# ScalarE rounds the first five weight chunks, POOL's share of the first phase is smaller, and TensorE's order at the seams changes

## The diff under test

ScalarE rounds the first five split chunks instead of three; VectorE still subtracts for three, POOL now subtracts for the other two without a DMA of its own. In the stream of the first phase the second value chunk and the second query-key chunk change places. POOL's share of the stream before the first seam ends at chunk 14 instead of 18, so it makes 11 low parts there, and the next phase's share grows by four. Context, biases and other small inputs are loaded behind the first phase's chunks, the layer-norm parameters ahead of all chunks, and the six whole chunks after split chunk 9 instead of 7. A memset of the keys goes behind the first root. At the ends of phases with fold units, the last unit (the last two ahead of the masked phase) goes behind the turning of the input. In cross-attention one query product and one output projection change their places. Ahead of the last two phases TensorE runs 15 products that nobody reads, and 5 such products at the kernel's start.

```diff
 PHASES = [("self", 0), ("cross", 0), ("ff", 0), ("self", 1), ("cross", 1), ("ff", 1), ("masked", 0),
           ("self", 2), ("cross", 2), ("ff", 2)]
 MASKED_PHASE = 6
+WARM_PRODUCTS = 5
+IDLE_PRODUCTS = {8: 15, 9: 15}
 EARLY_CONTEXT = MASKED_PHASE + 2
 FOLD_AFTER = {1: 0, 2: 1, 4: 2, 5: 3}
 FOLD_NAMES = ("MK", "MQ", "MV", "MO")
 CHUNKS_OF = {
-    "self": ["QK0", "V0", "V1", "QK1", "O0", "QK2", "QK3", "O1"],
+    "self": ["QK0", "V0", "QK1", "V1", "O0", "QK2", "QK3", "O1"],
     "cross": ["Q0", "O0", "Q1", "O1"],
     "ff": ["GA0", "GA1", "D0", "GA2", "GA3", "D1"],
     "masked": [],
...
     WHOLE_NAMES += [(_g, f"{FOLD_NAMES[FOLD_AFTER[_g]]}{_u}") for _u in range(MPAIRS)]
 WHOLE_NAMES += [(EARLY_CONTEXT, _n) for _n in CONTEXT]
-WHOLE_AFTER = {7: 6, 20: 1, 22: 2, 23: 1, 25: 1, 26: 3, 31: 4, 39: 3, 40: 1, 44: 3, 48: 3}
+WHOLE_AFTER = {9: 6, 20: 1, 22: 2, 23: 1, 25: 1, 26: 3, 31: 4, 39: 3, 40: 1, 44: 3, 48: 3}
 STREAM = []
 for _n, _name in enumerate(SPLIT_NAMES):
     STREAM.append(_name)
...
 NTH = {i: n for part in (WHOLE, SPLIT) for n, i in enumerate(part)}
 BY_VECTOR = SPLIT[0:3]
 BY_POOL = SPLIT[3:]
-SPLIT_BY = [18, 22, 27, 36, 40, 45, 48, 54, 54, 54]
+BY_SCALAR = SPLIT[0:5]
+SPLIT_BY = [14, 22, 27, 36, 40, 45, 48, 54, 54, 54]
 def rows_of(i):
...
     def pe_turn_x(pe, g):
         masked = PHASES[g][0] == "masked"
+        for _ in range(IDLE_PRODUCTS.get(g, 0)):
+            nc.tensor.matmul(bankM[:, 0:P], ident[:, :], ident[:, :], start=True, stop=True)
         source = X if masked else xhat
         for j in range(JT):
             if masked:
...
             pe.wait_ge(x_done, JT * g)
             cross_values(pe, g, 1)
         for p in range(PAIRS):
+            if p == 0:
+                query(3)
             turn(p)
-            if p + 3 < PAIRS:
+            if 0 < p and p + 3 < PAIRS:
                 query(p + 3)
             if p == PAIRS - 4:
                 scores(PAIRS - 2)
-            if 2 <= p != PAIRS - 2:
+            if 2 <= p < PAIRS - 2:
                 o_project(pe, s, g, r, p - 2)
             if p >= 1:
                 weigh(p - 1)
-            if p == PAIRS - 2:
+            if p >= PAIRS - 2:
                 o_project(pe, s, g, r, p - 2)
             if p + 2 < PAIRS - 2:
...
     def pe_fold(pe, g):
+        ahead = MPAIRS - 2 if g + 1 == MASKED_PHASE else MPAIRS - 1
         if g in FOLD_AFTER:
-            for u in range(1, MPAIRS):
+            for u in range(1, ahead):
                 fold_unit(pe, g, u)
         if g + 1 < len(PHASES):
             pe_turn_x(pe, g + 1)
+        if g in FOLD_AFTER:
+            for u in range(ahead, MPAIRS):
+                fold_unit(pe, g, u)
     def pe_ff(pe, g):
         s, r = S["ff"], PHASES[g][1]
...
             if half == 0:
                 act.wait_ge(*stage_arrival(i))
             part = slice(half * CHUNK // 2, (half + 1) * CHUNK // 2)
-            copy(high(i)[:, part], staged(i)[:, part]).then_inc(vector_high, 1)
+            copy(high(i)[:, part], staged(i)[:, part]).then_inc(scalar_high, 1)
     def act_hT_high(act, g):
         for k in range(KT):
...
         qk_copy(0)
         if g == 0:
-            act_split(act, BY_VECTOR[2])
+            act_split(act, BY_SCALAR[2])
         v_copy(0)
+        if g == 0:
+            act_split(act, BY_SCALAR[3])
+            act_split(act, BY_SCALAR[4])
         exps(0)
         qk_copy(1)
         exps(1)
...
         load_table()
         if folds:
             fold_copy(1)
-            fold_copy(2)
+            if g + 1 != MASKED_PHASE:
+                fold_copy(2)
         if g + 1 == MASKED_PHASE:
             act_x_copy(act, g + 1)
+            fold_copy(2)
         elif g + 1 < len(PHASES):
             act_hT_high(act, g + 1)
         if folds:
...
         act_k_copy(act, BLOCKS - 1, 0)
         act_cross_v(act, EARLY_CONTEXT, 0)
         act_cross_v(act, EARLY_CONTEXT, 1)
+        act_hT_high(act, g + 1)
         act_k_copy(act, BLOCKS - 1, 1)
-        act_hT_high(act, g + 1)
     def minus(o, a, high_):
...
     def dve_split(dve, i, halves_=range(2)):
         for half in halves_:
-            dve.wait_ge(vector_high, 2 * BY_VECTOR.index(i) + half + 1)
+            dve.wait_ge(scalar_high, 2 * BY_SCALAR.index(i) + half + 1)
             part = slice(half * CHUNK // 2, (half + 1) * CHUNK // 2)
             minus(low(i)[:, part], staged(i)[:, part], high(i)[:, part]).then_inc(vector_split, 1)
...
         def high_load(i):
-            n = BY_POOL.index(i)
+            n = NTH[i] - len(BY_SCALAR)
             pool.wait_ge(*stage_arrival(i))
             if NTH[i] >= NSLOT:
                 pool.wait_ge(*released(SPLIT[NTH[i] - NSLOT]))
...
             for later in (chunks[n:n + 3] if n == 0 else chunks[n + 2:n + 3]):
-                high_load(later)
-            nth = BY_POOL.index(i)
-            hold(pool, high_loaded[nth % NSTAGE], 16 * (nth // NSTAGE + 1))
+                if later not in BY_SCALAR:
+                    high_load(later)
+            if i in BY_SCALAR:
+                hold(pool, scalar_high, 2 * BY_SCALAR.index(i) + 2)
+            else:
+                nth = NTH[i] - len(BY_SCALAR)
+                hold(pool, high_loaded[nth % NSTAGE], 16 * (nth // NSTAGE + 1))
             nc.gpsimd.tensor_tensor(low(i), staged(i), high(i).bitcast(F32), ALU.subtract).then_inc(pool_split, 1)
         if len(chunks) <= 2:
             between()
...
         @block.sync
         def _(sp):
             sp.dma_start(X[:, 0, :], x_tiles[:, 0, :]).then_inc(x_loaded[0], 16)
+            sp.dma_start(lnT[:, :, :, :], ln_in).then_inc(ln_loaded, 16)
             for i in range(NCHUNKS):
                 if i in WHOLE:
                     if NTH[i] >= NWHOLE:
...
                     if NTH[i] >= NSTAGE:
                         sp.wait_ge(*split_of(SPLIT[NTH[i] - NSTAGE]))
                     sp.dma_start(staged(i), w_in[i, 0:rows_of(i), :]).then_inc(stage_loaded[NTH[i] % NSTAGE], 16)
-                if i == NSTAGE - 1:
+                if i == SPLIT[len(CHUNKS_OF["self"]) - 1]:
+                    sp.dma_start(ctx[:, :, 0:NKEY], ctx_in).then_inc(ctx_loaded, 16)
                     for n in range(2):
                         sp.dma_start(bias[:, n, :], bias_in[n:n + 1, :].partition_broadcast(P))\
                             .then_inc(bias_loaded[n], 16)
...
             nc.gpsimd.memset(ones32[:, :], 1.0)
             nc.gpsimd.memset(mask32[:, :, :], 0.0).then_inc(consts_made, 1)
             nc.gpsimd.memset(ctx[:, :, NKEY:KEYP], 0.0).then_inc(ctx_padded, 1)
-            nc.gpsimd.memset(kT[:, :, :, :], 0.0).then_inc(keys_zeroed, 1)
             pool.wait_ge(consts_made, 2)
             nc.gpsimd.affine_select(out=ident[:, :], in_=ident[:, :], compare_op=ALU.not_equal, fill=1.0, base=0,
                                     pattern=[[-1, P]], channel_multiplier=1).then_inc(consts_made, 1)
...
             for g, (kind, _) in enumerate(PHASES):
                 if kind != "masked":
                     pool_rsqrt(pool, g)
+                if g == 0:
+                    nc.gpsimd.memset(kT[:, :, :, :], 0.0).then_inc(keys_zeroed, 1)
                 pool_stream(pool, [i for i in BY_POOL if streamed <= NTH[i] < SPLIT_BY[g]], lambda: pool_between(pool, g))
                 streamed = SPLIT_BY[g]
                 if kind == "masked":
...
         @block.scalar
         def _(act):
             act.dma_start(X[:, 1, :], x_tiles[:, 1, :]).then_inc(x_loaded[1], 16)
-            act.dma_start(lnT[:, :, :, :], ln_in).then_inc(ln_loaded, 16)
-            act.dma_start(ctx[:, :, 0:NKEY], ctx_in).then_inc(ctx_loaded, 16)
             act.wait_ge(warm_made, 1)
             nc.scalar.activation(warm[:, 1:2], warm[:, 0:1], ACT.Exp)
-            act_split(act, BY_VECTOR[0])
+            act_split(act, BY_SCALAR[0])
             act.wait_ge(ln_loaded, 16)
             act_hT_high(act, 0)
-            act_split(act, BY_VECTOR[1])
+            act_split(act, BY_SCALAR[1])
             for g, (kind, _) in enumerate(PHASES):
                 ACTE[kind](act, g)
         @block.vector
         def _(dve):
             nc.vector.memset(warm[:, :], 0.0).then_inc(warm_made, 1)
+            nc.vector.memset(prob[:, 0, 0:SEQ], 0.0).then_inc(warm_made, 1)
             dve_stats(dve, 0, lambda j: (x_loaded[j], 16))
             dve_xhat(dve, 0)
             dve_split(dve, BY_VECTOR[0])
...
         @block.tensor
         def _(pe):
+            pe.wait_ge(warm_made, 2)
+            for _ in range(WARM_PRODUCTS):
+                nc.tensor.matmul(bankM[:, 0:SEQ], prob[:, 0, 0:P], prob[:, 0, 0:SEQ], start=True, stop=True)
             pe.wait_ge(consts_made, 3)
             pe_turn_x(pe, 0)
             for g, (kind, _) in enumerate(PHASES):
```

(2 more changed lines are left out.)

## What the kernel has to compute

```python
# blocks 0, 1 and, behind the masked layer, 2 (16 heads of 64; context of 77 keys, 192 wide)
x = attention(layernorm(x), layernorm(x)) @ wo + bo + x        # "self"
x = attention(layernorm(x), ctx) @ wo + bo + x                 # "cross"
p = layernorm(x) @ w1 + b1                                     # "ff", 256 -> 2 x 1024
x = (p_a * gelu(p_gate)) @ w2 + b2 + x
# between blocks 1 and 2: 8 heads of 256 over the same 77 keys, mask on the keys
x = layernorm(softmax(mask(x @ Wq @ (ctx @ Wk).T / 16)) @ (ctx @ Wv) @ Wo + x)   # "masked"
```

## Where the time went without the edit

| | before |
|---|---|
| time, median of 3 runs | 418.74 us (411.06 to 420.16) |
| the profiled execution, its own time | 417.12 us |
| its span, slowest core (range of the 8) | 415.2 us (406.8 to 415.2) |
| TensorE busy (weight loads) | 369.1 us, 89% (304.8 us) |
| VectorE, ScalarE, POOL busy | 225.2, 196.7, 168.5 us |
| mean granted TensorE clock of that core | 0.933 |
| moved by DMA | 69.66 MB, mean 168 GB/s |
| chain that ended last, by engine | TensorE 69%, DMA 11%, issue 6%, POOL 5%, ScalarE 5%, VectorE 4% |

### One profiled run, no edit

The page is one execution under the profiler, slowest core; times in us unless marked ns, Lnnn a source line. Parts: engine busy times, 40 slices in busy tenths (PEclk is TensorE's granted clock), DMA queues, the critical chain, the costliest instruction groups (busy, mean ns, idle before and its releaser), DMA issues.

```text
span 415.2 us, 7317 instructions; the slowest of 8 cores (406.8 to 415.2 us)
## 1 busy us (share of the span) xinstructions
PE 369.1 (89%) x2560; PEld 304.8 (73%) x2560; DVE 225.2 (54%) x522; ACT 196.7 (47%) x685; POOL 168.5 (41%) x132
## 2 busy tenths in 40 slices
PE   2959999099989999999999999999899996799597
PEld 1747777078879987777677789878677874677496
DVE  4536775046645335777557544224637776366543
ACT  3525663056534424666375434342346663465342
POOL 2144787902453926808310727842114163100100
PEclk9968999569999889999999999899999999699889
DMA  7999699994269799915582388794025020000000
GB/s 214 336 245 275 206 311 330 291 273 154 74 214 280 240 230 290 281 68 195 134 294 76 112 254 254 213 333 131 0 78 176 2 103 0 13 2 1 2 0 27
DMA packets 21207, 69.66 MB, mean 168 GB/s; under 512 B 2866, under 2 KB 4786, under 8 KB 21170
## 3 DMA queue, kind: packets, MB, share of 16 engines
q1 hardware_dynamic: 12322, 41.32, 35.9%
q0 software_dynamic: 7344, 26.74, 19.3%
q10 hardware_dynamic: 1504, 1.13, 1.2%
HBM read 42.18 MB, written 0.26 MB: 102 GB/s over the span
## 4 chain that ended last, share of the span: by engine, by line
PE 69%; DMA 11%; issue 6%; POOL 5%; ACT 5%; DVE 4%; DVEq 0%; SPq 0%; POOLq 0%; ACTq 0%
PE O_ps L323 7%; DMA stage<-w_in 6%; DMA W<-stage 5%; PE A L272 4%; PE T L402 4%; POOL W L1254 4%; PE A L279 4%; PE A L273 4%; PE Q L272 3%; PE Q L279 3%; PE S L497 3%; PE Q L273 3%; PE S L388 3%; PE T L556 2%; ACT S L872 2%
## 5 line engine op out<-in xcount | busy, mean ns | idle before, releaser
L1254 POOL TENSOR_TENSOR W<-stage,W 128x1024 fp32r<-128x1024 f32 x51 | 120.6, 2372 | 30.9 <-DMA W<-stage 30.4
L1243 POOL DMA_DIRECT2D W<-stage x51 | 28.8, 566 | 123.4 <-PE A L279 49.0
L272 PE MATMUL Q<-hTh,W 128*128 128x256 f32 x132 | 40.9, 335 | 9.1 <-POOL W L1254 4.5
L872 ACT ACTIVATE S<-S,negmax 128x77 f32<-128x77 f32 x104 | 31.1, 300 | 17.0 <-DVE negmax L1105 13.9
L272 PEld LDWEIGHTS Q<-hTh,W 128*128 128x128 f32 x132 | 27.7, 210 | 13.3 <-issue 5.9
L273 PE MATMUL Q<-hTh,W 128*128 128x256 f32 x132 | 36.4, 301 | 0.0
L1226 POOL TENSOR_TENSOR rstd<-veps,halves 128x2 f32<-128x2 f32 x10 | 7.2, 725 | 66.8 <-DVE veps L971 66.8
L782 ACT ACTIVATE S<-S,negmax 128x256 f32<-128x256 f32 x66 | 29.8, 455 | 8.2 <-DVE negmax L1043 8.2
L710 ACT ACTIVATE oTh<-O_ps 128x256 fp32r<-128x256 f32 x48 | 18.5, 386 | 30.2 <-PE O_ps L323 30.0
L710 ACT ACTIVATE probT<-T 128x512 f32<-128x512 f32 x24 | 14.4, 598 | 30.0 <-PE T L402 30.0
L272 PE MATMUL A<-W,oTh 128*128 128x256 f32 x96 | 27.2, 305 | 1.4 <-ACT oTh L710 1.4
(11 more groups left out here) (201 smaller groups left out, 980.0 us busy)
## 6 DMA issues: line engine op xcount, KB each, us to landing
stage<-w_in SPq DMA_DIRECT2D x54, 512.0 KB, 5.8
W<-stage POOLq DMA_DIRECT2D x51, 512.0 KB, 6.6
W<-w_in SPq DMA_DIRECT2D x20, 384.0 KB, 9.1
W<-w_in SPq DMA_DIRECT2D x8, 512.0 KB, 6.3
bias<-bias_in ACTq DMA_DIRECT2D x7, 128.0 KB, 8.1
bias<-bias_in SPq DMA_DIRECT2D x2, 128.0 KB, 10.8
mln<-mln_in SPq DMA_DIRECT2D x2, 128.0 KB, 9.3
out<-X SPq DMA_DIRECT2D x2, 128.0 KB, 1.8
```

Of the source, the lines that this page charges most:

```text
L272: nc.tensor.matmul(o, lhs[0], rhs[0], start=(n in starts), stop=False, skip_group_check=True)
L872: e = nc.scalar.activation(scores, scores, ACT.Exp, bias=negmax[:, u, i:i + 1], accum_out=sums[:, u, i:i + 1])
L1243: pool.dma_start(high(i), staged(i)).then_inc(high_loaded[n % NSTAGE], 16)
L1254: nc.gpsimd.tensor_tensor(low(i), staged(i), high(i).bitcast(F32), ALU.subtract).then_inc(pool_split, 1)
```

## Measured

Run time went down by 5.0%.

The kernel now takes 392.62 us (median of 4, 390.72 to 393.76), against 417.26 us (median of 4) for the kernel before in the same comparison. The ratio is 0.9501, with a 95% interval of 0.9442 to 0.956: 5.0% faster, which is 20.6 us (392.62 / 0.9501 is 413.2).

What follows compares the result with a forecast made beforehand. TensorE was taken to bound the kernel. Savings of 10.3 + 4 + 3 + 3 + 4 + 4, about 28 us, would turn the profiled 417.1 us into 389 us, with a range of 380 to 401.

Steps and rivals of the forecast that it cites:

- the clock behind the first seam: Stretch behind the first seam's wait, at a granted clock of 0.61: without the wait, an estimated 4 us back.
- the products ahead of the last two phases: Last two cross and feed-forward seams: waits stay, but the clock behind them (0.79, 0.80) should hold, about 2 us each.
- The wait of 10.3 us at the first seam: TensorE's wait for the normalised input: should go, as the root no longer stands behind four chunk subtractions; 10.3 us.
- The early wait of 4.5 us for a chunk: TensorE's one wait for POOL's chunk should go; the chunk changing places now waits for POOL, so 3 us counted.
- the lower clock behind it: Stretch behind the wait for POOL's chunk, at a granted clock of 0.55: without the wait, an estimated 3 us back.
- ScalarE's rounding as the reason for the early wait's end: The 4.5 us wait for a chunk from POOL should go because ScalarE rounds that chunk; 3 us counted.
- Warm-up products, fold units and moved products: Warm-up products, reordered fold units and products moved in cross-attention fill gaps under a microsecond: some 4 us together.
- The counter-case: POOL merely moves its delay: late first subtract, TensorE stalled at the start, four deferred chunks late next phase; near 412 us.

## Looking back

### Why the prediction was right, and where it was off

The prediction gave 389 us with a range of 380 to 401, as a sum of six savings of 28 us; the time is 392.6. The direction, the mechanism and the range held. The main cause is the one named first: POOL serves its stream in order, and the reciprocal root that the first seam needs stood behind four chunk subtractions that nobody needed yet. With the root ahead of these four chunks and nothing else changed, the kernel took 399.8 us instead of 413.4, ratio 0.9638; with all of the change but this, 406.3 us, ratio 0.9759; with all, 0.9501. The two parts add up to more than the whole (3.6% and 2.4% against 5.0%), by no more than their intervals allow. The traces do not put this excess at the first seam: there the two save 12.2 and 0.9 us in the mean of the cores, against 13.6 for the whole change.

That the forecast lies within 4 us of the measured time is in part luck. The 28 us were taken from 417.1 us, an execution some 4 us longer than the 413.4 that the kernel before took as a median of seven; it had stretches with a granted clock near 0.81 that the traces of the other kernels do not have. By the ratio the change saved 20.6 us, so the sum is more than a third too large. In the mean of the cores the first phase gave 13.2 us where 16.3 were counted, the clock behind the first seam 1.4 where 4 were counted, the products ahead of the last two phases about 3 of 4, and all the rest some 4.3 of 4.

- **The wait of 10.3 us at the first seam should go.** In the mean of the eight cores it did: from 12.1 to 1.3 us. On the slowest core 4.5 us of it stayed. TensorE reached the seam there at 67.3 us (71.80 less the wait of 4.50) instead of 72.7 (83.04 less 10.34); the root came at 70.6 instead of 81.8. The prediction counted the whole old wait as gone and, beside it, an earlier arrival of TensorE; but a TensorE that comes earlier waits longer for the same root. POOL was late on that core because it had stood idle 11.1 us for a staged load that landed only at 52 us; with the six whole chunks put back to their old place in the load queue, the gap ended 7.5 us earlier in the mean of the cores (41.2 us instead of 48.6) and no root waited for POOL's stream, though the time hardly moved. With POOL's share cut to 14 chunks and nothing else changed, no first seam waited more than 1.1 us.
- **The early wait of 4.5 us for a chunk and the lower clock behind it, counted as 3 and 3.** The wait fell to 0.2 us, the window behind it from a granted clock of 0.55 to 1.00, and TensorE came to the seam 5.4 us earlier on the slowest core, nearly the 6 counted. But 4.5 us of this was handed to the seam, where POOL was then the later one. So the first phase on the slowest core gave 11.2 us (83.04 to 71.80), where 10.3 + 3 + 3 = 16.3 were summed. In the mean of the cores it is the arrival that falls short: 2.4 us earlier (69.8 to 67.4), for the wait of 4.5 us was that of one core, and 1.6 us in the mean of the eight; with the seam's 10.8 that makes 13.2. The savings of a phase that ends in a meeting of two engines do not add; the later engine sets the end.
- **ScalarE's rounding as the reason for the early wait's end.** ScalarE does round that chunk now, but it needed no greater share for it. With ScalarE back to three chunks and the rest of the change kept, the kernel took 393.6 us, ratio 0.9492, no measurable difference. The exchange of two chunks in the stream, which that kernel keeps, makes the chunk that TensorE used to wait for one of ScalarE's first three; no run undid the exchange alone. The other chunk then comes from POOL, and TensorE waits 1.8 to 3.5 us for it; in the changed kernel at most 1.3 us, as the prediction had allowed for.
- **The clock behind the first seam, counted as 4 us.** This is the term that was mis-sized most. On the slowest core the granted clock there only went from 0.61 to 0.66, for a wait remained. Phase 1, which begins with that stretch, shortened by 3.0 us in the mean of the cores (39.6 to 36.7), but 1.7 us of this is a fold unit that the change only moved behind the end of the phase. With POOL's share cut to 14 chunks alone, which moves no fold unit and takes nearly all of the wait away, phase 1 shortened by 1.4 us (to 38.2).
- **The products ahead of the last two phases, counted as 2 us each.** Right in kind: the work still stops for 3.4 us at each of the two seams, but the clock behind is higher, 0.89 and 1.00 over the stretches where it was 0.79 and 0.80. It does not hold everywhere: behind the first of the two, it still falls to 0.50 for some 3 us on three of the eight cores. Without these products the two phases take 3.1 us longer in the traces, 2.7 us on the six cores without another fall of the clock, where 4 us were counted; the kernel's time differs by 0.36% in the ratio, inside the interval.
- **Warm-up products, fold units and moved products, 4 us together.** Phases 1 to 7 together gave 8.8 us in the mean. With POOL's share cut to 14 chunks alone they gave 4.5 us: 1.4 us in phase 1 and 3.0 us in phases 2 to 7, which its edit does not touch and which go to the stretches near 0.81 in the profiled execution of the kernel before. What is left for the moves is about 4.3 us. They were not taken apart by a run. Nothing in it comes from the warm-up: on all eight cores products run at half rate again at the start of the work, see below, though no run leaves the warm-up out.
- **The counter-case, that POOL only moves its delay, to 412 us.** It did not come about. The chunks put off are on time: TensorE waits for none of them over 0.15 us on any core; its one wait on a chunk from POOL, for the second value chunk, is 0.2 us on the slowest core and 1.3 us at most on another.

### What to carry to other kernels

When an engine that serves a long queue in order also owes a short result to the critical path, look at what stands ahead of that result in its queue; here four chunks put behind it were worth 3.6%, most of the change. Savings on two engines that meet at a seam are to be summed per engine, and the later arrival taken, not added. A filler product is worth its place if real work follows at once; behind a further wait the clock can be lost again before it is used, as it was at the start here. A wait does not always cost the clock: behind waits of 1.8 to 3.5 us for one and the same chunk it fell on five cores and stayed at 1.00 on three. And a saving read from a single profiled execution holds what was particular to that execution, here some 3 us in phases 2 to 7; the same phases in a second trace show it.

### What was not expected of the hardware

The five warm-up products at the start run from 1.2 to 5.2 us, and on the slowest core and four others the four turns at about 7 us still follow each other as at full clock, 0.11 to 0.15 us apart; on the other three they come 0.21 us apart, as in the kernel before. Then TensorE waits, 2.7 us on the slowest core, for the first chunk's low part, and the next products come at half the rate, on all eight cores. The window from 8 to 15 us of the changed kernel, and products in it (TensorE's timeline):

```profile
8.00:15.00 7.00, 4.58 (x16) 4.04 (x17) 4.31 (x9) 4.56 (x10) 0.00 (x0) 0.52 0.90 308
```

```profile
7.07 0.30 PE L319 MATMUL M<-ident,xhat 128*128 128x128 f32 x1 [1.84 <-DVE xhat L996]
7.20 0.27 PE L319 MATMUL T<-ident,xhat 128*128 128x128 f32 x1
7.31 0.31 PE L319 MATMUL M<-ident,xhat 128*128 128x128 f32 x1
...
10.42 0.58 PE L277 MATMUL Q<-hTh,W 128*128 128x256 f32 x1 [2.69 <-DVE W L974]
10.80 0.41 PE L278 MATMUL Q<-hTh,W 128*128 128x256 f32 x1
11.01 0.41 PE L277 MATMUL Q<-hTh,W 128*128 128x256 f32 x1
```

The granted clock is 0.52 there on the slowest core, near its lower level of 1.2 GHz, and products of 256 columns start 0.21 us apart, against 0.12 us later in the trace at 1.00. At the very start the spacing has to decide, and not the granted clock: on core 4, whose products here are 0.21 us apart too, the same window reads 1.00,

```profile
8.00:15.00 7.00, 5.32 (x20) 4.32 (x20) 4.21 (x9) 4.46 (x10) 0.00 (x0) 1.00 0.98 319
```

and so it does on all cores of the kernel before, with the same spacing.

The first real product starts at 10.2 us in the mean of the cores, where it started at 9.9 before; on the slowest core the first chunk's low part sets it. The seam fillers have no such gap behind them: they end where the turns begin, with 0.64 and 0.19 us of waiting behind these, and the clock is still up there.

The Trainium skill, in the page "TensorE: Matmul & The Clock Gate", part 1 (The HAM clock gate), states that the lower clock is the default and that activity releases it. The traces agree at the last two seams, 0.79 and 0.72 without the products against 0.89 and 1.00 with them; at the start the rate was down again behind the two waits, of 1.8 and 2.7 us on the slowest core, between the warm-up and the work.
